# The second mixture's routing: rstd and scatters on GpSimd, weights by tanh, rows added by TensorE, VectorE's order redone, answers in 2 KB rows

**Profile.** The page is one execution under the profiler, slowest core; times in us unless marked ns, Lnnn a source line. Parts: engine busy times, 40 slices in busy tenths (PEclk is TensorE's granted clock), DMA queues, the critical chain, the costliest instruction groups (busy, mean ns, idle before and its releaser), DMA issues. The chain is left out here.

```text
span 711.4 us, 14265 instructions
## 1 busy us (share of the span) xinstructions
PE 547.7 (77%) x3813; PEld 435.4 (61%) x3813; DVE 415.6 (58%) x1789; ACT 342.8 (48%) x1142; POOL 384.3 (54%) x623
## 2 busy tenths in 40 slices
PE   2979979798898979887788999267789715497990
PEld 2757767576776757665577788146666614375770
DVE  3566666666666666667654233379989763562323
ACT  3646556564655656454444565145654202254660
POOL 6344446556555655645647444235775672666550
PEclk9999999999999999999999999769999855697995
DMA  8109800292000000000021320510110011123216
GB/s 264 20 11 334 308 24 9 89 381 91 20 14 26 10 30 7 13 16 9 24 53 58 81 64 30 164 46 21 39 31 1 15 38 44 39 67 84 75 31 177
DMA packets 50221, 50.81 MB, mean 71 GB/s; under 512 B 5520, under 2 KB 36531, under 8 KB 50147
## 3 DMA queue, kind: packets, MB, share of 16 engines
q1 hardware_dynamic: 33250, 27.93, 13.6%
q10 hardware_dynamic: 12192, 12.99, 5.4%
q0 software_dynamic: 4704, 9.00, 3.7%
HBM read 22.29 MB, written 28.52 MB: 71 GB/s over the span
## 5 line engine op out<-in xcount | busy, mean ns | idle before, releaser
L670 POOL TENSOR_SCALAR ARENA<-ARENA,RCP 128x128 f32<-128x128 f32 (+1 forms) x256 | 112.5, 455 | 145.8 <-DVE RCP L633 145.8
L522 ACT ACTIVATE ARENA<-ARENA,NEGM 128x128 f32<-128x128 f32 (+1 forms) x256 | 114.1, 447 | 136.7 <-DVE NEGM L611 136.7
L611 DVE CUSTOM_DVE_ANT_0 ARENA<-bank,MB 128x128 f32<-128x128 f32 (+1 forms) x256 | 75.9, 352 | 14.7 <-PE bank L345 13.2
L322 PE MATMUL bank<-SPLITS 128*128 128x256 f32 x384 | 63.9, 303 | 13.4 <-DVE SPLITS L576 12.5
L322 PEld LDWEIGHTS bank<-SPLITS 128*128 128x128 f32 x384 | 50.5, 193 | 34.1 <-issue 18.5
L345 PE MATMUL bank<-ARENA 64*128 64x128 f32 (+1 forms) x512 | 60.0, 354 | 9.8 <-ACT ARENA L473 9.8
L374 PE MATMUL bank<-ARENA 128*64 128x256 f32 (+1 forms) x512 | 55.8, 338 | 12.7 <-DVE ARENA L529 12.0
L529 DVE COPY ARENA<-bank 128x384 f32<-128x384 f32 x128 | 63.6, 538 | 2.5 <-PE bank L355 2.4
L633 DVE RECIPROCAL RCP<-RSUM 128x4 f32<-128x4 f32 x64 | 11.4, 178 | 91.2 <-ACT ARENA L522 90.3
L726 POOL TENSOR_TENSOR RSTD<-MV,HALF 128x4 f32<-128x4 f32 (+1 forms) x32 | 31.9, 996 | 59.6 <-DVE MV L720 59.5
L355 PE MATMUL bank<-ident,ARENA 128*128 128x128 f32 x384 | 56.4, 284 | 3.5 <-POOL ARENA L670 3.5
(11 more groups left out here) (284 smaller groups left out, 1320.0 us busy)
## 6 DMA issues: line engine op xcount, KB each, us to landing
slots<-WT ACTq DMA_DIRECT2D x1, 8840.0 KB, 27.4
slots<-WT SPq DMA_DIRECT2D x1, 8320.0 KB, 31.3
RAW<-slots SPq DMA_DIRECT2D x39, 65.0 KB, 1.9
OWN<-slots SPq DMA_DIRECT2D x39, 65.0 KB, 1.9
W1RAW<-in_L_ffn_W SPq DMA_DIRECT2D x8, 256.0 KB, 2.7
CS<-in_ctx SPq DMA_DIRECT2D x8, 128.0 KB, 2.1
X<-in_x ACTq DMA_DIRECT2D x4, 256.0 KB, 11.4
ARENA<-answers SPq DMA_DIRECT2D x4, 256.0 KB, 4.1
```

The lines of the kernel that those rows point to most:

```text
L322: last = pe.matmul(bK[:, side * N:(side + 1) * N], l[:, cols], r[:, tok:tok + N], start=k == 0, stop=k == 2)
L522: act.activation(SP[k][:, c:c + w], SP[k][:, c:c + w], ACT.Exp, bias=NEGM[k][:, i:i + 1], scale=-1.0, accum_out=RSUM[k][:, i:i + 1]).then_ ...
L611: dve.tensor_tensor_reduce(out=SP[k][:, c:c + w], in0=bS[i // 2][:, q * T:q * T + w], in1=m, scale=-DH ** -0.5, scalar=HUGE, op0=ALU.add, ...
L670: last = pool.tensor_scalar(SP[k][:, c:c + w], SP[k][:, c:c + w], RCP[k][:, i:i + 1], 1.0, ALU.mult, ALU.mult)
```

**Starting point.**

| what | value |
|---|---|
| time, median of 3 | 711.01 us (709.14 to 712.08) |
| profiled execution, its own time | 713.3 us |
| its span | 711.4 us, granted TensorE clock 0.918 on the mean |
| PE / PEld busy | 547.7 us (77%) / 435.4 us (61%) |
| DVE busy | 415.6 us (58%) |
| ACT busy | 342.8 us (48%) |
| POOL busy | 384.3 us (54%) |
| DMA | 50.81 MB, 50221 packets, 36531 of them of 512 B up to 2 KB |

**Reference program.**

```python
x = x + tanh(g_xattn[0]) * attention(layernorm(x), ctx, ...)
x = x + tanh(g_ffn[0])   * mixture_0(layernorm(x), ...)
x = x + tanh(g_xattn[1]) * decoder(layernorm(x), ctx, ...)
x = x + tanh(g_ffn[1])   * mixture_1(layernorm(x), ...)

# decoder, last third                      # mixture_1
h = relu(y @ w1 + b1)                      logits = xt @ gate_w.T
y = layernorm(y + h @ w2 + b2, g3, beta3)  top_v, top_i = top_k(logits, 2)
                                           top_w = softmax(top_v)
                                           y = sum over the two experts of top_w * ((silu(g) * u) @ w_down)
```

**Change tried.** GpSimd loses the softmax weights of the second mixture and the gamma/beta work of the feed-forward units. The weights come from w = gate * (0.5 +- 0.5 * tanh(difference / 2)), with the tanh on ScalarE. The normalised row (with gamma and beta) enters the feed-forward's sum as one more matmul with the identity per tile. VectorE and the other engines get a new written order, in the decoder's start, in the routing and in the first blocks. In both mixtures the row index is permuted, so that a partition reads its four answer rows of a chunk as one run of 2 KB, where it read four runs of 512 B.

```diff
@@ answer_loads (both mixtures), and the row index
-                              YD[m][w * CAP + k * W:w * CAP + (k + 1) * W, :].rearrange("(t p) d -> p t d", p=128)
+                              YD[m][w * CAP + k * W:w * CAP + (k + 1) * W, :].rearrange("(p t) d -> p t d", p=128)
...
-            pool.iota(IDXC[:, :, :], [[T, TILES], [CAP, 2]], base=0, channel_multiplier=1)
+            pool.iota(IDXC[:, :, :].rearrange("p (c t) w -> p c t w", t=CH), [[W, CHUNKS], [1, CH], [CAP, 2]], base=0, channel_multiplier=CH)
@@ dve_answers: chunks 0 and 1 only; dve_answer, dve_answer_stats hold the old update and stats
-            for k in range(2, CHUNKS):
-                update(k)
-                stats(k)
@@ dve_unit_fed
-            dve.wait_ge(s("dgb_done"), 2 * (n - UNITS + 1))
-            dve.tensor_tensor(YR[:, k * W:(k + 1) * W], t_bank(n, 0)[:, :], rows_of(n), ALU.add
-                              ).then_inc(s("dres_done"), 1)
+            tiles = lambda a: a.rearrange("p (t d) -> p t d", d=D)
+            dve.tensor_tensor(tiles(YR[:, k * W:(k + 1) * W]), tiles(t_bank(n, 0)[:, :]),
+                              BC[:, 7, :].unsqueeze(1).to_broadcast([128, CH, D]), ALU.add).then_inc(s("dres_done"), 1)
@@ dve_unit_choice
+            at_least(dve, s("u_tanh"), u)
+            dve.tensor_tensor(DIFFU[:, :], TOPU[:, :, 0], TOPU[:, :, 1], ALU.subtract).then_inc(s("u_diff"), 1)
@@ weights: pool_unit_weight is replaced by act_unit_tanh
-            pool.tensor_tensor(DIFFU[:, :], TOPU[:, :, 1], TOPU[:, :, 0], ALU.subtract).then_inc(c, 1)
-            pool.wait_ge(c, U_POW * u + 1)
-            pool.tensor_tensor(DEXPU[:, :], EULER[:, 0:CH], DIFFU[:, :], ALU.pow).then_inc(c, 1)
-            pool.wait_ge(c, U_POW * u + 2)
-            pool.tensor_scalar(DINVU[:, :], DEXPU[:, :], 1.0, None, ALU.add).then_inc(c, 1)
-            pool.wait_ge(c, U_POW * u + 3)
-            pool.tensor_tensor(DINVU[:, :], DINVU[:, :], MINUSU[:, :], ALU.pow).then_inc(c, 1)
+        def act_unit_tanh(act, u):
+            act.wait_ge(s("u_diff"), u + 1)
+            at_least(act, s("u_pay"), U_PAY * u)
+            act.activation(TANHU[:, :], DIFFU[:, :], ACT.Tanh, scale=0.5).then_inc(s("u_tanh"), 1)
@@ dve_unit_slots
-            dve.wait_ge(s("u_pow"), U_POW * (u + 1))
-            dve.tensor_scalar(PAYU[u][:, :, 0, D], DINVU[:, :], GATE[:, 3:4], None, ALU.mult).then_inc(c, 1)
+            dve.wait_ge(s("u_tanh"), u + 1)
+            for w in range(2):
+                dve.tensor_scalar(PAYU[u][:, :, w, D], TANHU[:, :], HG[:, w:w + 1], HG[:, 0:1], ALU.mult, ALU.add).then_inc(c, 1)
...
-            dve.tensor_tensor(PAYU[u][:, :, 1, D], PAYU[u][:, :, 0, D], DEXPU[:, :], ALU.mult).then_inc(c, 1)
@@ dve_decoder: the answers of chunks 2 and 3 go behind the maxima of units 0 and 1
+                if n == 0:
+                    dve_answer(dve, 2)
+                    dve_answer_stats(dve, 2)
+                    dve_answer(dve, 3)
+                if n == 1:
+                    dve_answer_stats(dve, 3)
...
             dve_unit_fed(dve, first + 1)
+            dve_unit_rows(dve, 0)
             dve_unit_stats(dve, first + 1)
-            dve_unit_rows(dve, 0)
+            dve_unit_choice(dve, 0)
             dve_final(dve, 1)
+            dve_unit_carry(dve, 0)
             dve_final_stats(dve, 1)
-            dve_unit_choice(dve, 0)
-            dve_unit_carry(dve, 0)
+            dve_unit_slots(dve, 0)
             dve_unit_fed(dve, first + 2)
-            dve_unit_slots(dve, 0)
...
             dve_unit_carry(dve, 1)
+            dve_unit_slots(dve, 1)
             dve_final(dve, 2)
-            dve_unit_slots(dve, 1)
@@ dve_blocks1: when the routing of groups 2 and 3 is done between the blocks i
-                if i == 0: choice(2), carry(2)   | i == 1: final(3)        | i == 2: slots(2), table
-                if i == 6: choice(3), carry(3)   | i == 8: slots(3), table
+                ahead of block 0: choice(2), carry(2) | i == 0: final(3)   | i == 1: slots(2), counts
+                if i == 7: choice(3) | i == 8: carry(3) | i == 10: slots(3), table
@@ pe_blocks1
-                if i == 7:
+                if i == 9:
                     pe_unit_ranks(pe, 3)
                     pe_unit_counts(pe, 3)
@@ pool_blocks1
-            pool_unit_weight(pool, 2)
             for i in range(NB):
+                if i < 4:
+                    pool_unit_scatter(pool, 2, 2 * i, 2 * i + 2)
                 pool_block_scatter(pool, NB + i)
-                if i < 3:
-                    pool_unit_scatter(pool, 2, 3 * i, min(3 * i + 3, 2 * CH))
...
-                if i == 3:
-                    pool_unit_weight(pool, 3)
-                if 5 <= i < 8:
-                    pool_unit_scatter(pool, 3, 3 * (i - 5), min(3 * (i - 5) + 3, 2 * CH))
+                if 8 <= i < 12:
+                    pool_unit_scatter(pool, 3, 2 * (i - 8), 2 * (i - 8) + 2)
@@ pe_unit_down: the row itself is added by a matmul; routing of groups 0 and 1 is put inside
+                rows = t_bank(n, 0)[:, t * D:(t + 1) * D]
+                pe.matmul(rows, buf(YT, n, U * 512)[:, t * T:(t + 1) * T], ident[:, :], start=True, stop=False)
                 for m in range(hc):
...
@@ GpSimd's order behind the attention units
-                if n + 1 >= UNITS:
+                if UNITS <= n + 1 < 2 * UNITS:
                     pool_unit_affine(pool, n + 1)
-            pool_rstd(pool, 0, U * QB, G_FF[0])
-            pool_unit_affine(pool, LAST_UNIT - 1)
-            pool_rstd(pool, 0, U * QB, G_DEC[0])
-            pool_rstd(pool, U * QB, U * QB, G_FF[1])
-            pool_unit_affine(pool, LAST_UNIT)
-            pool_rstd(pool, U * QB, U * QB, G_DEC[1])
-            pool_unit_weight(pool, 0)
+            for k in range(2):
+                pool_rstd(pool, k * U * QB, U * QB, G_FF[k])
+                pool_rstd(pool, k * U * QB, U * QB, G_DEC[k])
             pool_unit_scatter(pool, 0, 0, CH)
             pool_rstd(pool, 2 * U * QB, U * QB, G_FF[2])
             pool_unit_scatter(pool, 0, CH, 2 * CH)
-            pool_unit_weight(pool, 1)
-            pool_unit_scatter(pool, 1, 0, CH)
+            pool_unit_scatter(pool, 1, 0, 2 * CH)
             pool_rstd(pool, 2 * U * QB, U * QB, G_DEC[2])
-            pool_unit_scatter(pool, 1, CH, 2 * CH)
```

More of the change, by code:

```diff
@@ L215, in build @@
         TOPU = sb("TOPU", [128, CH, 8])
-        DIFFU, DEXPU, DINVU = (sb(f"DU{k}", [128, CH]) for k in ("IFF", "EXP", "INV"))
-        MINUSU = sb("MINUSU", [128, CH])
+        DIFFU = sb("DIFFU", [128, CH])
+        TANHU = sb("TANHU", [128, CH])
+        HG = sb("HG", [128, 2])
         PIDXU = [sb(f"PIDXU{k}", [128, CH, 2], i32) for k in range(UNITS)]
@@ L262, in build @@
                      "xt_ready hi_done lo_done up_ready sil_done act_done at_ready atc_done yp_ready yo_done "
-                     "u_rows u_xt u_xc u_lg u_top u_which u_pick u_carry u_rank u_slot u_pow u_pay u_scat0 u_scat1 u_scat2 u_scat3 "
+                     "u_rows u_xt u_xc u_lg u_top u_which u_pick u_carry u_rank u_slot u_diff u_tanh u_pay u_scat0 u_scat1 u_scat2 u_scat3 "
                      "u_index fill1_done beta_done m1_done").split():
@@ L1150, in pool_blocks, with dve_answer, dve_answer_stats @@
                         pool_route_scatter(pool, last, 2 * (i - 3) + j, 1)
-        def dve_answers(dve):
[L1153 to L1165, removed]
+        def dve_answer(dve, k):
+            xc = X[:, k * W:(k + 1) * W]
+            dve.wait_ge(s(f"in_loaded{k}"), in_blocks(k) + 32)
+            dve.tensor_tensor(xc, xc, YL[0][k], ALU.add).then_inc(s("m0_chunk_done"), 1)
+            dve.wait_ge(s("m0_chunk_done"), ONE + 2 * k + 1)
+            dve.tensor_tensor(xc, xc, YL[1][k], ALU.add).then_inc(s("m0_chunk_done"), 1)
+        def dve_answer_stats(dve, k):
+            dve_stats(dve, X, k * CH, CH, G_MIX + k, (s("m0_chunk_done"), ONE + 2 * k + 2))
+        def dve_answers(dve):
+            dve_answer(dve, 0)
+            dve_answer_stats(dve, 0)
+            dve_answer(dve, 1)
             dve_unit_normalised(dve, 0)
-            stats(1)
-            for k in range(2, CHUNKS):
-                update(k)
-                stats(k)
+            dve_answer_stats(dve, 1)
         for name in ("dy_ready dyt_ready dyt_done dgb_done ds_ready dneg_done dexp_done drcp_done dt_ready0 dt_ready1 dpt_done0 dpt_done1 "
@@ L1319, in dve_final_stats @@
             dve_stats(dve, X, k * U * QB, U * QB, G_DEC[k], (s("dfin_chain"), 2 * k + 2))
-        U_CARRY, U_POW, U_PAY = CH + 2, 4, 3
+        U_CARRY, U_PAY = CH + 2, 3
         bW = [P[5], P[7], P[7], P[7]]
@@ L1359, in dve_unit_choice @@
         def dve_unit_choice(dve, u):
-            waits_alone(dve, s("ident_ready"), (s("u_pow"), U_POW * u), (s("u_lg"), u + 1))
+            waits_alone(dve, s("ident_ready"), (s("u_lg"), u + 1))
             for t in range(CH):
@@ L1421, in dve_unit_slots @@
             c = s("u_pay")
-            dve.wait_ge(s("u_pow"), U_POW * (u + 1))
```

(83 more changed lines are left out.)

**Estimate beforehand.** It took VectorE to bound the decoder, GpSimd's scatters the routing, and scatter waits then TensorE the blocks; 2.5 + 4 + 2 + 3.8 - 2.5 + 2.5 = 12.3 us off 711, given as 698.5 us, range 690 to 706.

**Effect.** The edit saved 0.86% of the run time.

The changed kernel takes 704.75 us (median of five runs, 702.04 to 705.87) where the kernel before takes 710.88 us: a ratio of 0.9914, with a 95% interval of 0.9887 to 0.9942. That is 6.1 us less, and 4.1 to 8.0 us by the interval.

The account below looks back on a forecast made before the run.

Parts of the forecast that it names:

- Decoder start: Before unit 1's maxima: adding and measuring answer chunks 2 and 3 moves into VectorE's idle time, 2.5 us gained.
- GpSimd's gamma and beta work slows VectorE: Decoder: four GpSimd passes go, two or three collided with work on the path; 4 us gained, replacement matmuls fit under VectorE's time.
- Choosing group 0 ahead of the last normalisations: Routing at the decoder's end: the earlier choice starts group 0's scatters about 2 us earlier.
- The power chain between the groups: GpSimd between the scatters of groups 0 and 1: the power chain and the wait behind it go, 3.8 us gained.
- Blocks: Second mixture's blocks: group 2 scattered about 2 us earlier, group 3's later, alternating scatters lose 4.5 us; net 2.5 us lost.
- Ends: Answer reads in 2 KB runs: 1.5 us less at the last read, 1 us less after the first mixture.
- its own strongest rival: 12 us wait before block 17, and new matmuls and tanh delay a decoder waiting on TensorE and ScalarE: 715 us; slower 0.05.

**Why the prediction was right in direction and twice too large.**

The forecast was 698.5 us, 12.3 us off (12.3 off 711 is 698.7; the 698.5 is a slip); 6.1 us came, to 704.75 us. **The main cause of the measured gain is the softmax weights leaving GpSimd's queue**: with them computed by powers on GpSimd again, and all else changed, the kernel took 713.13 us, 8.2 us more, and block 0 of the second mixture started 7.8 us later, of the 9.6 us that the whole change had gained there. **The main cause of the shortfall is that the decoder's last units wait for TensorE**, where the forecast took VectorE as the bound. Up to group 0's first scatter the forecast had 9.5 us (1 us from faster reads after the first mixture and the first three terms below), and 4.2 came. In the 21.66 us ahead of group 0's logits TensorE was busy for 21.31 us, and VectorE waited for it three times, 2.47, 1.19 and 4.07 us. The parts, undone one at a time, do not add up to the whole (each time difference carries 2.4 to 2.8 us of uncertainty, that of group 3's order 4.4 us, and the parts overlap).

- *Decoder start, 2.5 us, from work moved into VectorE's idle time.* Right in size. The 2.59 us wait went; with the two answer chunks put back in front, the routing's first scatter came 2.7 us later, and the time rose 1.1 us, too little to tell from zero.
- *GpSimd's gamma and beta work slows VectorE, 4 us counted; the matmuls that replace it fit under VectorE's time.* This is the first failed step. VectorE's own saving was priced about right: with that work put back on GpSimd, three groups of its instructions took 7.9 us where they take 3.4 us. But VectorE was not the bound for all of it. With the work put back and the identity matmuls out, the wait for unit 8's sum fell from 2.47 to 0.15 us, the first scatter came only 1.65 us later, and the time rose by 0.4 us, not told from zero. The identity matmuls did not fit under VectorE's time: ten of them, 0.22 us each, stand in TensorE's nearly unbroken work ahead of group 0's logits. What they cost the kernel, at most 2.2 us there by that count, is an estimate; no run takes them alone. The trace before showed VectorE without idle time at these sums; it could not show how close behind TensorE was. The GPSIMD Engine Reference of the Trainium skill (section Key points) says that GpSimd shares its SBUF interfaces with VectorE, in contention with VectorE instructions that have two SBUF inputs or run in a 2-port mode. The traces agree: the first final normalisation, which has two, took 1.14 us alone and 3.23 us beside GpSimd's passes. The normalisation that scales one tile input was slowed too, from 1.11 to 2.54 us; the traces do not show its mode.
- *Choosing group 0 ahead of the last normalisations, 2 us earlier.* The place was wrong. VectorE reached the choice early and waited 4.07 us for TensorE's logits, which stand inside unit 10's matmuls, so the first scatter gained 0.4 us. With this order of groups 0 and 1 put back the time rose 2.3 us, hardly told from zero; the trace has block 0 1.2 us and block 9 1.9 us later, through group 1's slots.
- *The power chain between the groups, 3.8 us.* Right in the stream of scatters: from its start to its end it shrank from 25.07 to 20.13 us, 4.9 us, as one rstd also left it. But the prediction priced only this gap. The same four instructions also stood ahead of group 0's first scatter, where they were on the chain that ended last in the kernel before (558.67 to 561.1 us). In the new order they would stand behind an rstd that waits for VectorE's statistics, 3.8 us when put back. They stood in the queue ahead of group 3's scatters too.
- *Blocks, net 2.5 us lost.* The second failed step, by 1.4 to 1.9 us. Group 2's part, 2 us, came (block 0 to block 9 went from 29.7 to 27.6 us). Group 3's later and interleaved scatters, priced at 4.5 us, cost 6.6 us from block 9 to block 17 (21.9 to 28.5 us). With group 3's earlier places alone put back the kernel took 699.97 us, 4.8 us less, and block 17 came 4.9 us sooner, so the order itself was priced about right. The other 1.6 us stand in that run already between block 9 and group 3's first scatter, 7.0 us where it was 5.4 us before; what makes them was not isolated. TensorE idled 11.18 us ahead of block 17 where it had idled 2.78 and 1.99 us.
- *Ends, 1.5 and 1 us.* Measured 2.0 us at the last read and 0.4 us after the first mixture; with 512-byte runs put back, 2.7 us in all.

The forecast named its own strongest rival: a wait of 12 us before block 17, and new matmuls that hold up a decoder which waits on TensorE, at 715 us. Both happened, the first with 11.18 us. That the time is still 704.75 us is in part luck: the powers were worth more than the one gap that was priced, and this cancels a part of what the decoder fell short by.

Counted from the first mixture's last scatter, the traces give 8.2 us where 12.3 was forecast. Up to group 0's first scatter 5.3 us are missing, and the stream of scatters gave back 1.1 us. Together, up to the last scatter of groups 0 and 1, the terms make 13.3 us and 9.1 came, 4.2 less; from there to block 17 they lose 2.5 us and 3.9 were lost, 1.4 more; the read gave 0.5 us more than forecast. The last 1.0 us goes with the clock: from block 17 to the last read the profiled execution took 50.1 us before and 49.1 us after, at a granted clock of 0.90 and 0.94 between 640 and 690 us. Over this stretch itself the clock was 0.91 and 0.95, and three runs with the new code there at 0.91 took 49.8 to 49.9 us. So most of it is read as clock and not as code; it was not isolated. Without it the traces give 7.2 us, within the 4.1 to 8.0 us that the timed runs allow.

The tanh itself took 0.20 us, and ScalarE loaded tables four times (1283 ns each) in both kernels. The Trainium skill's page ScalarE: Activation LUTs (section Table sets: the hidden batching unit) lists tanh in the set of exp, by which no load is added behind the decoder's exponentials. The count agrees. But the tanh is not free in ScalarE's queue. Group 2's waits 2.00 us for VectorE ahead of block 0's first silu, with the table load for silu behind it, and the silu starts 3.24 us behind block 0's first expert matmul. Before, and with the powers put back, it was 1.68 us. Whether that costs the kernel time was not isolated.

**What to carry to other kernels.**

When one engine issues a stream of transfers that others wait for, small arithmetic in that engine's queue costs its own time, the handshake around it, and whatever wait stands in front of it in program order; price all three, at every place where it occurs. A gain at one station of a relay ends at the next station that waits for another engine: before counting it, look how close behind the next engine in line is. And work moved off one engine lands on another: ask whether that one has idle time just there, as TensorE here had not. Moving work later to smooth a pipeline is free only if nothing downstream gates on it; here two blocks of delay in one group's slots cost about 4.9 us by the traces.

**What the runs showed of the hardware beyond expectation.**

Two executions can differ before the change has acted at all, by one wait and the granted TensorE clock behind it. The windows of the kernel before (us, busy time of each engine, clock, DMA share, GB/s):

```profile
390.00:392.00 2.00, 0.00 (x0) 0.00 (x0) 0.00 (x0) 0.55 (x3) 1.55 (x2) 1.00 0.44 131
...
394.00:396.00 2.00, 2.00 (x9) 1.70 (x8) 0.52 (x2) 0.84 (x3) 0.97 (x1) 0.50 0.41 112
```

and of the kernel after:

```profile
390.00:392.00 2.00, 1.69 (x9) 1.34 (x10) 0.55 (x2) 0.40 (x3) 1.45 (x2) 1.00 0.41 117
...
394.00:396.00 2.00, 2.00 (x13) 1.63 (x12) 0.62 (x2) 0.99 (x4) 1.28 (x2) 1.00 0.32 84
```

Before, TensorE idled 2.74 us just there, and the clock then fell to the lower of its two levels, 0.50 (1.2 of 2.4 GHz); after, the wait was 0.63 us and the clock stayed. In the profiled run with the powers put back the same wait was 2.67 us and the clock was at 0.50 from 396 to 400 us. In the first mixture the eight kernels traced here differ in nothing but the numbering of the answer rows, yet its last scatter fell anywhere from 446.8 to 453.0 us. The clock is not all of it: with the 512-byte reads put back the scatter came at 449.9 us, at a full clock from 365 to 445 us. Two profiles are compared stage by stage from a common event, not by their spans.
